# Expert stage of a one-core network: choice, weight copies and bias columns shared by VectorE and GpSimd

**Trace summary.** One profiled execution on the slowest core, in us unless ns is written; L12 is line 12 of the kernel. 1 busy time (PEld: TensorE's weight loads), 2 busy tenths in 40 slices (PEclk: granted clock), 3 DMA queues, 4 the chain that ended last, 5 costly groups with the idle time before them and its releaser, 6 DMA issues.

```text
span 69.2 us, 1689 instructions
## 1 busy us (share of the span) xinstructions
PE 58.1 (84%) x589; PEld 38.6 (56%) x596; DVE 42.5 (61%) x185; ACT 37.7 (55%) x88; POOL 12.2 (18%) x25
## 2 busy tenths in 40 slices
PE   3998997997999388899978399997999899999520
PEld 1313466995877345599756359593434433897100
DVE  3878927898778873152562824942636369479950
ACT  0623496570757954534389414899656433764810
POOL 6995170000982000000000000000000004400000
PEclk9999999999999999999999999999999999999995
DMA  0899967930000000000000000000000000000022
GB/s 1 230 381 237 243 205 201 211 52 0 0 9 0 5 0 0 0 0 0 9 0 0 0 0 5 9 0 0 0 0 0 0 0 5 0 9 0 0 73 78
DMA packets 5528, 3.40 MB, mean 49 GB/s; under 512 B 2896, under 2 KB 5072, under 8 KB 5520
## 3 DMA queue, kind: packets, MB, share of 16 engines
q1 hardware_dynamic: 5056, 2.59, 16.3%
q10 hardware_dynamic: 288, 0.44, 1.7%
q0 software_dynamic: 176, 0.27, 1.2%
HBM read 3.03 MB, written 0.26 MB: 48 GB/s over the span
## 4 chain that ended last, share of the span: by engine, by line
PE 43%; DVE 23%; ACT 15%; issue 8%; DMA 5%; DVEq 3%
PE ps L775 40%; DMA xg<-in_x 5%; ACT dsb L375 3%; DVEq L283 2%; ACT f L388 2%; ACT L462 2%; DVE w1s L716 2%; ACT e_sd L381 2%; DVE f_st L532 2%; PE ps L810 2%; ACT t L375 2%; DVE e_st L532 2%; DVE xp L601 1%; DVE gst L580 1%; DVE pv L676 1%
## 5 line engine op out<-in xcount | busy, mean ns | idle before, releaser
L775 PE MATMUL ps<-zeros 128*128 128x512 bf16 x63 | 20.2, 423 | 1.5 <-DVE zeros L574 1.2
L775 PEld LDWEIGHTS ps<-zeros 128*128 128x128 bf16 x70 | 6.4, 105 | 9.6 <-issue 4.2
L364 POOL TENSOR_TENSOR fb<-f,b2s 128x256 f32<-128x256 f32 x2 | 1.5, 735 | 37.9 <-DVE b2s L739 37.9
L775 PE MATMUL ps<-fT,w1s 64*128 64x256 f32 x16 | 5.5, 426 | 0.4 <-DVE w1s L716 0.3
L486 ACT ACTIVATE h<-ps,fb1T 128x256 f32<-128x256 f32 x8 | 3.8, 471 | 3.8 <-PE ps L775 3.8
L775 PE MATMUL ps<-wt,xw 128*64 128x128 f32 x64 | 4.5, 279 | 0.4 <-issue 0.4
L375 ACT ACTIVATE dsb<-ps 32x256 f32<-32x256 f32 x8 | 3.0, 376 | 2.3 <-PE ps L775 2.1
L775 PEld LDWEIGHTS ps<-wt,xw 128*64 128x64 f32 x64 | 3.5, 136 | 1.0 <-issue 0.6
L775 PEld LDWEIGHTS ps<-fT,w1s 64*128 64x128 f32 x16 | 2.4, 184 | 2.8 <-issue 1.9
L775 PEld LDWEIGHTS ps<-w2s,h 128*128 128x128 f32 x32 | 3.6, 192 | 0.3 <-ACT h L486 0.3
L775 PE MATMUL ps<-wpg,dsb 128*128 128x128 f32 x16 | 2.8, 298 | 1.2 <-ACT dsb L375 1.1
(11 more groups left out here) (178 smaller groups left out, 121.2 us busy)
## 6 DMA issues: line engine op xcount, KB each, us to landing
fw<-in_L_ffn_W SPq DMA_DIRECT2D x3, 256.0 KB, 4.2
wvT<-in_wvT SPq DMA_DIRECT2D x1, 260.0 KB, 4.5
xg<-in_x ACTq DMA_DIRECT2D x1, 256.0 KB, 3.4
x<-in_x SPq DMA_DIRECT2D x1, 256.0 KB, 4.0
wq<-in_L_attn_Wq SPq DMA_DIRECT2D x2, 128.0 KB, 4.0
wk<-in_L_attn_Wk SPq DMA_DIRECT2D x2, 128.0 KB, 4.3
fb<-in_L_ffn_b POOLq DMA_DIRECT2D x1, 256.0 KB, 4.4
out<-res SPq DMA_DIRECT2D x2, 128.0 KB, 1.7
```

The lines of the kernel that those rows point to most:

```text
L364: pool.tensor_tensor(fb[:, 4 * i:4 * i + 4, :].rearrange("p (s l) c -> p s (l c)", s=NS), f[:, 4 * i:4 * i + 4, :].rearrange("p (s l) c -> ...
L775: return pe.matmul(dst, lhsT, rhs, start=start, stop=stop)
```

**Starting point.**

| | us |
|---|---|
| median of 3 runs | 71.14 |
| lowest and highest | 70.98, 72.2 |
| the profiled execution | 71.06 |
| its span, first to last instruction | 69.2 |
| pick written (choice known) | 49.94 |
| last gelu ends | 60.06 |
| last second-layer product ends | 63.2 |

**Task.**

```python
logits = jnp.mean(x, axis=1) @ Wr + br
routing_weights = jax.nn.softmax(logits, axis=-1)
expected_loads = routing_weights.sum(axis=0) * (N / B)
scale = jnp.where(expected_loads > capacity, capacity / expected_loads, 1.0)
routing_weights = jax.nn.softmax(routing_weights * scale, axis=-1)
...
top_w, top_i = jax.lax.top_k(rw_tok, K)
top_w = jax.nn.softmax(top_w, axis=-1)
...
h = jax.nn.gelu(jnp.einsum('nd,edf->enf', xf, W1) + b1[:, None, :], approximate=False)
y = jnp.einsum('enf,efd->end', h, W2) + b2[:, None, :]
...
out = _layer_norm(out + x, gamma, beta)
```

**Change tried.**

- The samples with l = 0 (0 and 2) stay with VectorE, those with l = 1 (1 and 3) go to GpSimd: loading the indices, copying `w1s` (`first_layer`), and making `w2s`.
- The chosen bias columns are copied into `b1s` by the same two engines (eight copies of 128x1), and ScalarE reads them there. It loads no indices any more.
- GpSimd makes its part of `w2s` in two steps: four copies into `w2c_g`, then two products of 128x128 with the gates. It makes the gated bias of its samples in `b2t` (two copies, a product, an addition for each) between the others and the additions into `fb`.
- `FIRST` orders the first layer by expert, then sample, so that products of rows 0 to 63 and of rows 64 to 127 alternate. The zero products between them are gone; ahead of the stage `two_best` has one less and `choice` two more. The gates product stands ahead of `h2`, not `h4`.

```diff
-        "logits": 2, "loads": 3, "scaled": 2, "two_best": 3, "choice": 2, "expert": 1, "sample": 2, "norm3": 5}
+        "logits": 2, "loads": 3, "scaled": 2, "two_best": 2, "choice": 4, "norm3": 5}
...
-FIRST = [(t, k, l) for t in range(BH) for l in range(2) for k in range(TOPK)]
+FIRST = [(t, k, l) for t in range(BH) for k in range(TOPK) for l in range(2)]
...
+        def first_layer(eng, b, copied, bias):
+
+            t_, l = divmod(b, 2)
+            r = slice(l * C, (l + 1) * C)
+            mine = choice(eng, b)
+            for k in range(TOPK):
+                eng.tensor_copy(w1s[r, t_, k, :].unsqueeze(1), fw1[r, bass.ds(mine[k], 1), :]).then_inc(copied, 1)
+            if l:
+                eng.wait_ge(copied, TOPK * (t_ + 1))
+            for k in range(TOPK):
+                eng.tensor_copy(b1s[:, b, k:k + 1], fb1T[:, bass.ds(mine[k], 1)]).then_inc(bias, 1)
+            return mine
...
@@ GpSimd @@
+            chosen = {}
+            for i, b in enumerate((1, 3)):
+                chosen[b] = first_layer(pool, b, made["w1s_g"], made["b1s_g"])
+                pool.wait_ge(made["b1s_g"], TOPK * (i + 1))
+            for i, b in enumerate((1, 3)):
+                for k in range(TOPK):
+                    pool.tensor_copy(w2c_g[:, i, k, :].unsqueeze(1), fw2[:, bass.ds(chosen[b][k], 1), :]).then_inc(made["w2c_g"], 1)
+            wait_read(pool, "gates")
+            pool.wait_ge(made["w2c_g"], 2 * TOPK)
+            for i, b in enumerate((1, 3)):
+                pool.tensor_tensor(w2s[:, b, :, :], w2c_g[:, i, :, :], gate[:, b, :].unsqueeze(2).to_broadcast([P, TOPK, C]), ALU.mult).then_inc(made["w2s_g"], 1)
...
             for i in range(BH):
+                b = 2 * i + 1
+                for k in range(TOPK):
+                    pool.tensor_copy(b2t[:, k, :].unsqueeze(1), fb2[:, bass.ds(chosen[b][k], 1), :]).then_inc(made["bias_parts"], 1)
+                pool.wait_ge(made["bias_parts"], (TOPK + 1) * i + TOPK)
+                pool.tensor_tensor(b2t[:, :, :], b2t[:, :, :], gate[:, b, :].unsqueeze(2).to_broadcast([P, TOPK, C]), ALU.mult).then_inc(made["bias_parts"], 1)
+                pool.wait_ge(made["bias_parts"], (TOPK + 1) * (i + 1))
+                pool.tensor_tensor(b2s[:, b, :], b2t[:, 0, :], b2t[:, 1, :], ALU.add).then_inc(made["b2s_g"], 1)
+                pool.wait_ge(made["b2s_g"], i + 1)
                 pool.wait_ge(made["b2s"], i + 1)
...
@@ ScalarE @@
-            act.wait_ge(made["choice"], 1)
-            chosen = [choice(act, b) for b in range(2)]
...
-                act.activation(h[:, b, k, :], bank(f"h{i}")[:, 0:HW], ACT.Gelu, bias=fb1T[:, bass.ds(chosen[b][k], 1)]).then_inc(read_a, 1)
+                act.activation(h[:, b, k, :], bank(f"h{i}")[:, 0:HW], ACT.Gelu, bias=b1s[:, b, k:k + 1]).then_inc(read_a, 1)
...
@@ VectorE @@
+            chosen = {0: first_layer(dve, 0, made["w1s"], made["b1s"])}
+            dve.wait_ge(made["exp_second"], 2)
+            dve.reciprocal(rs[:, 4:5], rs[:, 3:4])
+            dve.tensor_scalar(rs[:, 5:6], etop[:, 0:1], etop[:, 1:2], 0.5, ALU.subtract, ALU.mult).then_inc(made["gate_difference"], 1)
+            chosen[2] = first_layer(dve, 2, made["w1s"], made["b1s"])
...
@@ TensorE @@
-                if i == 4:
+                if i == 2:
...
-                if i:
-                    keep_warm(f"h{i}", WARM["expert" if k else "sample"])
-                pe.wait_ge(made["w1s"], i + 1)
+                pe.wait_ge(made["w1s_g" if l else "w1s"], TOPK * t_ + k + 1)
...
-                pe.wait_ge(made["w2s"], 4 * (t_ + 1))
+                pe.wait_ge(made["w2s"], TOPK * (t_ + 1))
+                pe.wait_ge(made["w2s_g"], t_ + 1)
```

More of the change, by code:

```diff
@@ L211, in build @@
         w2s = sb("w2s", [P, B, TOPK, C])
+        b1s = sb("b1s", [P, B, TOPK])
         b2s = sb("b2s", [P, B, C])
+        b2t = sb("b2t", [P, TOPK, C])
+        w2c_g = sb("w2c_g", [P, 2, TOPK, C])
         h = sb("h", [P, B, TOPK, HW])
@@ L237, in build @@
         made = {k: sem("done_" + k) for k in (
-            "taps", "e", "wqs", "wks", "wqm", "wkm", "wqc", "wkc", "prob", "f", "gate", "w1s", "w2s", "b2s", "n", "bn_std", "e_g", "e_nb", "attn_in", "f_g", "n_g",
+            "taps", "e", "wqs", "wks", "wqm", "wkm", "wqc", "wkc", "prob", "f", "gate", "w1s", "w1s_g", "w2s", "w2s_g", "b1s", "b1s_g", "b2s", "b2s_g", "bias_parts", "w2c_g", "n", "bn_std", "e_g", "e_nb", "attn_in", "f_g", "n_g",
             "e_rs", "f_rs", "n_rs", "f_nb", "n_nb", "attn_out", "e_var", "e_std", "f_var", "f_std", "n_var", "n_std", "result",
@@ L710, in _ @@
             dve.wait_ge(dma["w_ffn"], 48)
[L711 to L724, removed]
+            dve.wait_ge(dma["fb1"], 16)
+            chosen = {0: first_layer(dve, 0, made["w1s"], made["b1s"])}
[3 more added lines that the diff above has]
+            chosen[2] = first_layer(dve, 2, made["w1s"], made["b1s"])
+            dve.wait_ge(made["gate_tanh"], 1)
+            dve.wait_ge(dma["const"], 16)
+            dve.scalar_tensor_tensor(gdiag[:, :], sign_of, rs[:, 6:7], offs_of, ALU.mult, ALU.add).then_inc(made["gate_rows"], 1)
             wait_chunk(dve, "gates")
@@ L728, in _ @@
             wait_read(dve, "gates")
+            for b in (0, 2):
+                second_layer(dve, b, chosen[b], made["w2s"])
             dve.wait_ge(dma["fb2"], 16)
[L730 to L735, removed]
-                    ins = dve.tensor_scalar(b2s[:, b, :].unsqueeze(1), fb2[:, bass.ds(chosen[b][0], 1), :], gate[:, b, 0:1], None, ALU.mult)
-                link(ins)
-                for b in bs:
-                    ins = dve.scalar_tensor_tensor(b2s[:, b, :].unsqueeze(1), fb2[:, bass.ds(chosen[b][1], 1), :], gate[:, b, 1:2], b2s[:, b, :].unsqueeze(1), ALU.mult, ALU.add)
-                ins.then_inc(made["b2s"], 1)
+            for b in (0, 2):
+                link(dve.tensor_scalar(b2s[:, b, :].unsqueeze(1), fb2[:, bass.ds(chosen[b][0], 1), :], gate[:, b, 0:1], None, ALU.mult))
+                dve.scalar_tensor_tensor(b2s[:, b, :].unsqueeze(1), fb2[:, bass.ds(chosen[b][1], 1), :], gate[:, b, 1:2], b2s[:, b, :].unsqueeze(1), ALU.mult, ALU.add).then_inc(made["b2s"], 1)
             def result(i):
```

10 lines of the change are left out of this document (7 added, 3 removed), and 2 rows, old and new, of the table CHUNKS.

**Predicted.** TensorE's product order, zeros included, was taken to bound the kernel, then GpSimd's row: second `fb` at 61.6, third `add_output` at 61.7 instead of 62.39, so 71.06 - 0.7 = 70.4 us, range 69.2 to 72.4.

**Effect.** Faster: a run takes 4.1% less time than it did.

| | before | changed |
|---|---|---|
| median, us | 71.2 (4 runs) | 69.0 (4 runs) |
| lowest to highest | 70.98 to 72.2 | 68.09 to 70.0 |
| the profiled execution | 71.06 | 68.09 |
| its span | 69.2 | 66.0 |
| pick written | 49.94 | 49.57 |

Some executions of either kernel fall into a slower state of some per cent, here one of the four before (72.2) and two of the four after (69.69 and 70.0), so the ratios in this document are those of the other runs alone. Here it is 0.9587, 95% interval 0.9529 to 0.9646: 4.1% faster. Forecast were 70.4 us, 69.2 to 72.4, and no measurable change as the likeliest.

What follows compares the result with a forecast made beforehand.

Steps and rivals of the forecast that it cites:

- fixed tail of 6.8 us: From the third `add_output` to the end of the span, set by VectorE's order: 6.8 us, taken as unchanged.
- the sum of GpSimd's row: GpSimd's small instructions from 49.97 us to its second addition into `fb`, done at 61.52, or 61.6 with the interface charge.
- first sample, load to bias copies: GpSimd's index load (0.70), register addresses, `w1s` copies and bias copies for its first sample: 2.14 us.
- second sample: The same GpSimd instructions for its second sample, with a load of 0.50: 1.94 us.
- four copies to `w2c_g`: GpSimd's four copies for its part of the second-layer weights: 1.26 us.
- two products into `w2s`: GpSimd's two products of 128 elements with the gates, 0.50 + 0.57 us, ending at 56.42.
- each round of bias and `fb`: On GpSimd, done twice: two copies, a product, an addition and the addition into `fb`, 2.55 us.
- the shared interface, on GpSimd: GpSimd's loss from sharing an interface with VectorE: 0.1 us over the whole; VectorE was charged 0.3 before `gdiag`.
- the lower line: Lower estimate for GpSimd's products or sums of two tensors, through 0.23 us: 0.43 for 128 elements, 0.36 for 64.
- The quick GpSimd: Rival: GpSimd's copies and products cheaper, second `fb` at 60.6, third `add_output` at 60.7, 69.4 us; chance 0.25.
- The slow GpSimd: Rival: copies cost 0.40 us each without overlap, loads 0.7, third `add_output` at 63.9, 72.6 us; chance 0.14.
- The clock rival: TensorE falls to the lower of its two clocks in the expert stage's gaps: 71.2 us; chance 0.09.

Runs made afterwards that it cites:

- e3: The changed kernel with one more 128x256 addition on GpSimd ahead of its bias parts, result unread: 68.95 us, ratio 0.9723 to the kernel before.
- e4: The changed kernel with two zero products ahead of each first-layer pair but the first: ratio 0.9635 to the kernel before, third `add_output` 9.71 us after `pick`.
- e2: The changed kernel with the gated biases of samples 1 and 3 given back to VectorE: 67.44 us, ratio 0.9505 to the kernel before.
- e6: The changed kernel without the copied bias columns; ScalarE loads its own indices and reads the biases by register address: 67.3 us, ratio 0.9444 to the kernel before.
- e5: The changed kernel again, unaltered, on a second chip: 68.6 us, ratio 0.9661 to the kernel before.
- e1: The kernel before with only TensorE's new order and no zero products in the stage, gates product still ahead of `h4`: 68.98 us, ratio 0.9686.
- e8: The changed kernel with the gates product moved back behind the fourth first-layer product: ratio 0.964 to the kernel before, third `add_output` 9.70 us after `pick`.
- e9: The same kernel as e1, measured again on another chip: 69.6 us, ratio 0.9781 to the kernel before.
- e10: The changed kernel with TensorE's part undone, leaving only the work split between VectorE and GpSimd: 71.04 us, ratio 1.0022 to the kernel before.
- e7: The changed kernel with the edits of e2, e6 and e8 together, VectorE's loads for samples 1 and 3 in its waits: 68.11 us, ratio 0.9504.
- e11: The kernel of e7 with the gated bias of sample 3 given to GpSimd again: 66.85 us, ratio 0.9427 to the kernel before.

**Why the prediction was wrong.**

**What was right.** That the end passes from TensorE to GpSimd's row of instructions, that the third `add_output` waits for its second addition, the fixed tail of 6.8 us (6.78), and that TensorE's and ScalarE's gain is only in part used. e3 (no slack on GpSimd) and e4 (1.4 us of slack on TensorE) show it, and e2 and e6, in which a shorter row on GpSimd brings the end forward. The clock kept its level in the changed kernel's stage; the gap in front of `gdiag` was 0.86 us (1 expected).

**The step that failed** is the sum of GpSimd's row. The forecast put the end of its second `fb` 11.66 us after `pick` (61.6 - 49.94); it came at 9.66. The mechanism stood and every term was too large, by 0.2 to 0.5 us, with the two loads in them alone as expected (measured from the start of a term to the start of the next; the first starts 0.12 us after `pick`):

| term | forecast, us | measured, us |
|---|---|---|
| first sample, load to bias copies | 2.14 | 1.93 |
| second sample | 1.94 | 1.72 |
| four copies to `w2c_g` | 1.26 | 1.05 |
| two products into `w2s` | 1.07 | 0.70 |
| each round of bias and `fb` | 2.55 | 2.05 and 2.09 |
| the shared interface, on GpSimd | 0.1 | none seen |

GpSimd's groups by shape in that stretch:

```profile
L408 POOL TENSOR_TENSOR fb<-f,b2s 128x256 f32<-128x256 f32 x2 | 1.4, 724 | 0.2
L296 POOL COPY w1s<-fw 64x128 f32 x4 | 1.1, 295 | 30.2 <-DVE pick L748 29.5 <-POOL b1s L300 0.7
L401 POOL COPY b2t<-fb 128x64 f32 x4 | 0.8, 240 | 0.0
L403 POOL TENSOR_TENSOR b2t<-b2t,gate 128x128 f32<-128x128 f32 x2 | 0.8, 401 | 0.2
...
L394 POOL TENSOR_TENSOR w2s<-w2c_g,gate 128x128 f32<-128x128 f32 x2 | 0.8, 398 | 0.1
L405 POOL TENSOR_TENSOR b2s<-b2t 128x64 f32<-128x64 f32 x2 | 0.6, 320 | 0.2
L300 POOL COPY b1s<-fb1T 128x1 f32 x4 | 0.6, 186 | 0.3 <-POOL w1s L296 0.3
```

A copy of 64 elements takes 0.24 us and follows the one before after 0.175 (0.76 less 0.24, over three), where I had 0.33 and 0.23; one of a single column 0.19 and 0.12, where I had 0.28 and 0.18. The loads were as expected, 0.70 and 0.52. My measure for copies of one run of float32 were copies into `taps`, with rows of 4 and 5 elements of bfloat16, and I took their 0.18 us of fixed cost as it stood. Whether it is the short rows that make those copies dearer no run shows. The products of 128 elements took 0.40, and the additions of 64 elements 0.32, where I took 0.50 and 0.40. Both lie below the 0.43 and 0.36 that I called the lower line, and these two do not come out of the rows: from 0.23 for 8 elements the line through 0.73 for 256 gives 0.47 and 0.34, and the one through 1.04 for 512 gives 0.42 and 0.32. The 512-element row is a product with a broadcast operand, as those of 128 are; the plain additions of 64 and 256 elements put 128 at 0.45, and the product took 0.40, though no run tells whether multiplication or the broadcast makes it cheaper. So I had no lower bound, and the low end of the range, built from these figures, was 69.2 and not 68.1. The estimate by the Trainium skill's GPSIMD Engine Reference, section Performance versus the Vector engine, with 2.17 ns an element and a fixed 0.2 us of my own, was 0.48 and 0.34: nearer for the addition (0.32). The page's figure per element agrees with the two sizes of plain addition here, 0.32 for 64 and 0.72 for 256, 2.1 ns an element.

That makes 2.0 us of the 2.3 by which the forecast was too high. The rest is `pick` itself, which came 0.37 us earlier in this profile (e5's came 0.2 later than before's), of which 0.15 more around the span took a part back (68.09 - 66.04 against 71.06 - 69.17).

**Smaller misses, without effect on the end.** Gelus that do not wait follow each other after 0.37 us, though one lasts 0.47 (six in 2.30); I had 0.48, and h2 started earlier than forecast too, so the last gelu came at 6.30 after `pick` and not 7.6. VectorE lost 0.1 us to GpSimd before `gdiag`, not 0.3 (the first pair of `w1s` copies took 0.45 instead of 0.35); `gdiag` was done 2.8 us after `pick` and not 3.6. Six products of the first layer took 1.57 us, 0.26 each, against 0.70 for one alone, so products on different rows of the array overlap well in this order. No run puts two products on the same rows directly behind each other, so how much of this is due to the different rows is not shown. The Trainium skill, in TensorEngine Tiling (Array Packing), section Key Properties, says that different tiles of the array can load weights and multiply in parallel; the rows agree (0.70 for one product alone, 0.80 for a pair).

**The rivals.** The quick GpSimd (69.4 us, 0.25) was the right rival, and even it was too slow by 1.1 us counted from `pick`. The slow GpSimd did not come. The clock rival did not come in the changed kernel, but in e1, e8 and e9 the clock did fall within this stage: where TensorE was on the path (e1 against e9) it cost 1.3 us up to the third `add_output`, where it wasn't (e8) 0.16 in all.

**What to carry to other kernels.**

Zero products between real ones, put there to keep the clock up, are not free when the engine is on the path: here they and the order held the stage for 2.4 us, and work shared out on other engines brought nothing until both had changed (e10). After such a change count the new path instruction by instruction on the engine that takes over, and then take off it what others can do in their waits: ScalarE's four index loads cost 0.16 us there and saved 1.1. An operation that the trace doesn't show is bounded by rows of the same access pattern, and where there are none the low end has to lie well below the nearest row, not at it.

**What was not expected of the hardware.**

- Small GpSimd operations overlap with their successors in the trace: 0.24 us for a copy of 128x64, but 0.175 from start to start; 0.19 and 0.12 for 128x1.
- Where VectorE and GpSimd work side by side, nearly all of the loss is VectorE's: beside GpSimd's operations a pair of its own took 0.81 instead of 0.48 (`b2s` in e2), while GpSimd's addition of 128x256 took 0.72 to 0.75 us in every kernel.
- The stage repeats to 0.02 us between profiles, while `pick` ahead of it moves between 49.6 and 51.5 us. Counted from an event at the start of the changed stage even 0.05 us between e7 and e11 can be seen (8.13 and 8.12 in the two profiles of that kernel, 8.08 in the one of e11), which the whole times do not show.
